# One scan over both sequences of a Mamba-2 mixer, and a projection split around a transpose

**Trace summary.** How to read it: one execution, slowest core, us unless ns; L and a number is a source line. 1 busy time by engine, 2 the same in 40 slices (tenths; PEclk the granted TensorE clock), 3 DMA queues, 4 the chain that set the end, 5 groups by cost and what they waited for, 6 DMA issues and landing times. The chain is left out here.

```text
span 2713.1 us, 63154 instructions
## 1 busy us (share of the span) xinstructions
PE 2415.5 (89%) x21026; PEld 1888.9 (70%) x21026; DVE 2139.1 (79%) x4214; ACT 1777.6 (66%) x3201; POOL 1631.4 (60%) x1450
## 2 busy tenths in 40 slices
PE   3537389999999999999999399999999999999997
PEld 3525367777777777777777377777777777777775
DVE  7775368887888788878888588887888788878886
ACT  2414267776777677777777477777777677767775
POOL 3127456665666666666666266666666666666664
PEclk9868689999999999999999799999999999999999
DMA  5839540000000000000000400000000000000001
GB/s 175 313 72 229 151 85 11 23 11 17 18 16 19 16 19 12 15 12 24 11 24 11 169 23 12 23 11 24 11 23 12 24 11 16 19 16 19 16 19 64
DMA packets 89563, 121.90 MB, mean 45 GB/s; under 512 B 12710, under 2 KB 62544, under 8 KB 88400
## 3 DMA queue, kind: packets, MB, share of 16 engines
q1 hardware_dynamic: 73196, 95.51, 10.9%
q0 software_dynamic: 10256, 13.11, 3.0%
q10 hardware_dynamic: 5780, 9.02, 1.1%
HBM read 83.38 MB, written 42.61 MB: 46 GB/s over the span
## 5 line engine op out<-in xcount | busy, mean ns | idle before, releaser
L1269 POOL TENSOR_TENSOR xdec<-xdt,gr 128x512 f32<-128x512 f32 x258 | 269.4, 1044 | 812.8 <-DVE xdt L1459 812.8
L1452 DVE SCALAR_TENSOR_TENSOR conv<-psX,gr,conv 128x256 f32<-128x256 f32 x1560 | 666.2, 477 | 69.1 <-ACT conv L1346 68.0
L1362 ACT ACTIVATE psSeg<-psSeg 128x512 f32<-128x512 f32 x520 | 302.7, 582 | 486.8 <-PE psSeg L1595 483.7
L1622 PEld LDWEIGHTS psYd<-xdt,dec 128*64 128x64 f32 x8192 | 262.0, 138 | 189.2 <-issue 189.2
L1466 DVE TENSOR_TENSOR dec<-psSeg,CBT_e 128x512 f32<-128x512 f32 x520 | 355.0, 683 | 26.3 <-ACT psSeg L1362 25.4
L1507 DVE TENSOR_TENSOR acc<-acc,psSO 128x256 f32<-128x256 f32 x258 | 108.2, 419 | 306.7 <-PE psSO L1657 306.7
L1286 POOL TENSOR_TENSOR y<-y,zs 128x512 f32<-128x512 f32 x256 | 329.4, 1287 | 20.1
L1283 POOL TENSOR_TENSOR y<-y,xt 128x512 f32<-128x512 f32 x256 | 330.5, 1291 | 0.0
L1622 PE MATMUL psYd<-xdt,dec 128*64 128x64 f32 x8192 | 298.1, 226 | 4.0 <-issue 4.0
L1346 ACT ACTIVATE conv<-psX,gr 128x256 f32<-128x256 f32 x520 | 278.3, 563 | 25.7 <-PE psX L1572 16.8
L1572 PE MATMUL psX<-xn_hi,wx_hi 128*128 128x260 f32 x1048 | 224.8, 296 | 65.7 <-issue 65.7
(11 more groups left out here) (264 smaller groups left out, 5488.7 us busy)
## 6 DMA issues: line engine op xcount, KB each, us to landing
wexp<-in_w_expert SPq DMA_DIRECT2D x32, 384.0 KB, 4.7
wst<-in_L_attn_W_in ACTq DMA_DIRECT2D x16, 512.0 KB, 3.6
wst<-in_L_attn_W_out SPq DMA_DIRECT2D x16, 512.0 KB, 3.9
wst<-in_L_attn_W_in SPq DMA_DIRECT2D x16, 512.0 KB, 3.6
gr<-grp_dram SPq DMA_DIRECT2D x18, 272.0 KB, 3.3
grp_dram<-grp SPq DMA_DIRECT2D x1, 4352.0 KB, 14.9
odd_dram<-zrow SPq DMA_DIRECT2D x1, 4224.0 KB, 26.5
segL<-acs_dram SPq DMA_DIRECT2D x264, 12.0 KB
```

The source lines that it names most:

```text
L1269: nc.gpsimd.tensor_tensor(xdec[n % 2][:, :, :], xdt[n % 2][:, :, :], per_head(n, 2), ALU.mult).then_inc(xdec_ok, 1)
L1362: nc.scalar.activation(psSeg[:, :, :], psSeg[:, :, :], ACT.Exp).then_inc(exp_ok, 1)
L1452: nc.vector.scalar_tensor_tensor(cacc[q % 2][:, j, :], x_bank(G, q, j)[:, k:k + SEG], const(q, j, k), cacc[q % 2][:, j, :], ALU.mult, ALU. ...
L1622: mm = nc.tensor.matmul(psYd[t0:t0 + P // 2, h, :], dec[(n // SG) % 2][:, n % SG, h, t0:t0 + P // 2], xdt[n % 2][:, h, :], start=True, sto ...
```

**Old kernel.**

- median of 3 runs: 2711.46 us
- the profiled execution's own time / its span: 2714.76 / 2713.1 us
- TensorE busy: 2415.5 us (89%)
- VectorE / ScalarE / GpSimd busy: 2139.1 (79%) / 1777.6 (66%) / 1631.4 (60%)
- mean granted TensorE clock: 0.958
- 384 to 1500 us (loop of the first scan): TensorE busy: 1087.88 of 1116 us
- 1560 to 2690 us (loop of the second): TensorE busy: 1103.69 of 1130 us
- 1510 to 1530 us: TensorE busy, DMA share: 0 us; 1.06 and 1.04

**Computes.**

```python
xn = layernorm(x)
zxbcdt = xn @ W_in                      # z 4096 | x 4096, B 128, C 128 | dt 64 (64 heads of 64)
x, Bt, Ct = silu(conv4(xBC) + conv_b)   # causal convolution of 4 taps along the sequence
# state space scan: Y = (C B^T * decay) (x dt)  +  C state_in * decay
y = (Y_diag + Y_off) + x * D
yf = y * silu(z)
yf = yf * rsqrt(mean(yf * yf, over all 4096 channels) + 1e-5) * norm_weight
out = x_in + yf @ W_out + moe(xn)       # the experts are finished before the scan (res_dram, odd_dram)
```

**Modification.**

`change` and the second call of `scan` are gone. One scan has 8 turns. Its middle turns (the last of the first sequence, the first of the second) and its last are written out, the others stay loops (three turns, two turns). During the last group of the first sequence the second's xn is loaded in 8 units through a ring of four new buffers and split by ScalarE and VectorE, and CT, Btok and CBT are replaced pair by pair as they come free. `acc` goes to DRAM (`acc_dram`) in pairs; in the next turn the sums of squares are closed, and each pair is reloaded with its residual, scaled and stored. The same ring and splitting serve the beginning of the first sequence, inside the scan's own block. In every step the first of z's three passes comes ahead of `turn_y`, the other two behind it.

```diff
-            for b in range(B):
-                with signals(nc) as sem:
-                    change(nc, sem, locals(), b)
-                with signals(nc) as sem:
-                    scan(nc, sem, locals(), b)
             with signals(nc) as sem:
-                change(nc, sem, locals(), B)
+                scan(nc, sem, locals())
+            with signals(nc) as sem:
+                finish(nc, sem, locals())
...
+    def turns(eng, step):
+        with eng.Fori(0, TURN_B - 1) as G:
+            for n in range(STEPS):
+                step(G, n, 0)
+        for G in (TURN_B - 1, TURN_B):
+            for n in range(STEPS):
+                step(G, n, G // TURN_B)
+        with eng.Fori(TURN_B + 1, TURNS - 1) as G:
+            for n in range(STEPS):
+                step(G, n, 1)
+        for n in range(STEPS):
+            step(TURNS - 1, n, 1)
...
+                    if isinstance(G, int) and G == TURN_B - 1:     # SyncE, per pair of steps
+                        if gl == 1:
+                            load_unit(1, k)
+                        if gl == 1 and k >= 2:
+                            load_pair(k - 2)
+                            keep_acc(k - 2)
...
+                    if isinstance(G, int) and G == TURN_B - 1 and n >= NC:       # ScalarE, even steps
+                        unit_high(1, n // 2 - NC // 2)
...
+                if isinstance(G, int) and G == TURN_B - 1 and n >= NC and even:  # VectorE
+                    unit_low(UNITS + n // 2 - NC // 2)
                 add_out(G, n)
+                if isinstance(G, int) and G == TURN_B:
+                    if n == 1:
+                        need(dve, sq_ok, at(G, 0) + 1)
+                        rstd(nc, v, 0, link, 0)
+                    if n == 4:
+                        dve.wait_ge(f_sqrt, 1)
+                        rstd(nc, v, 0, link, 1)
+                    if 8 <= n < 8 + NC:
+                        close(n - 8)
...
+            def begin_z(G, n):
+                if chunk(n) == 0:
+                    need(pe, wl_ok, 4 * group(G, n) + 2)
+                need(pe, z_ok, at(G, n))
+                z_passes(n, 0, 1)
+
+            def end_z(G, n):
+                z_passes(n, 1, 3).then_inc(z_mm, 1)
...
                 state(G, n)
+                begin_z(G, n + 2)
                 turn_y(G, n)
-                proj_z(G, n + 2)
+                end_z(G, n + 2)
```

More of the change, by code:

```diff
@@ L972, in stage_e @@
     TU = GT // 2
-    OUT_DONE = 4 * 16
     CREDIT = 4
@@ L984, in stage_e @@
         acc = sb("acc", [P, NC, HID])
+        ring = [sb(f"ring{i}", [P, 2 * HID]) for i in range(4)]
+        ve, rt, r0, r1 = (sb(f"f_{n}", [P, NC]) for n in ("ve", "rt", "r0", "r1"))
         wx = hi_lo("wx", [P, KT, GC])
@@ L1006, in stage_e @@
         with signals(nc) as whole:
-            o_out, rest_in = whole("o_out"), whole("rest_in")
-            for b in range(B):
-                with signals(nc) as sem:
-                    change(nc, sem, locals(), b)
-                with signals(nc) as sem:
-                    scan(nc, sem, locals(), b)
-            with signals(nc) as sem:
-                change(nc, sem, locals(), B)
[L1017 to L1028, removed]
+            o_out = [whole(f"o_out{i}") for i in range(3)]
@@ new lines, in stage_e, with rstd @@
+            with signals(nc) as sem:
+                scan(nc, sem, locals())
+            with signals(nc) as sem:
+                finish(nc, sem, locals())
+def rstd(nc, v, b, link, part):
+    ve, rt, r0, r1, ssq = (v[n] for n in ("ve", "rt", "r0", "r1", "ssq"))
+    if part == 0:
+        sums = ssq[:, b * (NG + 1) * NC:(b + 1) * (NG + 1) * NC].rearrange("p (g c) -> p c g", c=NC)
+        link(nc.vector.tensor_reduce(r1[:, :], sums, AX.X, ALU.add))
+        link(nc.vector.tensor_scalar(ve[:, :], r1[:, :], 1.0 / INTER, EPS, ALU.mult, ALU.add))
+    else:
+        link(nc.vector.reciprocal(r0[:, :], rt[:, :]))
+        link(nc.vector.tensor_tensor(r1[:, :], r0[:, :], r0[:, :], ALU.mult))
+        link(nc.vector.tensor_tensor(r1[:, :], r1[:, :], ve[:, :], ALU.mult))
+        link(nc.vector.tensor_scalar(r1[:, :], r1[:, :], -0.5, 1.5, ALU.mult, ALU.add))
+        link(nc.vector.tensor_tensor(r0[:, :], r0[:, :], r1[:, :], ALU.mult))
@@ L1034, in change @@
[L1034 to L1129, removed]
-                        nc.vector.tensor_tensor(xn[1][:, :, c0:c0 + TQ], stage[q], xn[0][:, :, c0:c0 + TQ], ALU.subtract).then_inc(xn_lo, 1)
-                    for t in range(GT):
-                        dve.wait_ge(w_hi, 2 * KT + t + 1)
-                        nc.vector.scalar_tensor_tensor(wo[lo][:, t, :], out_w(t), norm_w(t), wo[hi][:, t, :], ALU.mult, ALU.subtract).then_inc(xn_lo, 1)
@@ L1136, in scan, with _, link @@
-def scan(nc, sem, v, sq):
+    rows = lambda a, q: a[b * L + q * TQ:b * L + (q + 1) * TQ, :].rearrange("(c p) d -> p c d", p=P)
+    r_in = [sem(f"r_in{q}") for q in range(NQ)]
+    f_chain, f_sqrt, f_done = (sem(n) for n in ("f_chain", "f_sqrt", "f_done"))
+    with nc.Block() as block:
+        @block.sync
+        def _(sp):
+            for q in range(NQ):
+                sp.dma_start(res[q], rows(res_dram, q)).then_inc(r_in[q], 16)
+            for q in range(NQ):
+                sp.wait_ge(f_done, CQ * (q + 1))
+                sp.dma_start(rows(out_rows, q), res[q]).then_inc(o_out[2], 16)
+            sp.wait_ge(o_out[0], 16 * NC // 4)
+            sp.wait_ge(o_out[1], 16 * NC // 4)
+            sp.wait_ge(o_out[2], 16 * NQ)
+        @block.scalar
+        def _(act):
+            act.wait_ge(f_chain, 2)
+            nc.scalar.activation(rt[:, :], ve[:, :], ACT.Sqrt).then_inc(f_sqrt, 1)
+        @block.vector
+        def _(dve):
+            count = [0]
+            def link(ins):
+                count[0] += 1
+                ins.then_inc(f_chain, 1)
+                dve.wait_ge(f_chain, count[0])
+            rstd(nc, v, b, link, 0)
+            dve.wait_ge(f_sqrt, 1)
+            rstd(nc, v, b, link, 1)
+            for c in range(NC):
+                if c % CQ == 0:
+                    dve.wait_ge(r_in[c // CQ], 16)
+                a = res[c // CQ][:, c % CQ, :]
+                nc.vector.scalar_tensor_tensor(a, acc[:, c, :], r0[:, c:c + 1], a, ALU.mult, ALU.add).then_inc(f_done, 1)
@@ L1138, in scan @@
+def scan(nc, sem, v):
     (ident, ssq, xn, CT, Btok, CBT, acc, wx, wz, wo, wst, gr, segR, segL, cacc, xs, zs, dec, xt, xdt, xdec, S, Sd, y, yT, junk, flat,
-     psX, psZ, psT, psSO, psSeg, psYo, psYd, STEPS, TURNS, SEGS, HH, TU, CREDIT, OUT_DONE) = (v[n] for n in (
+     psX, psZ, psT, psSO, psSeg, psYo, psYd, STEPS, TURNS, SEGS, HH, TU, CREDIT, ring, ve, rt, r0) = (v[n] for n in (
          "ident ssq xn CT Btok CBT acc wx wz wo wst gr segR segL cacc xs zs dec xt xdt xdec S Sd y yT junk flat "
-         "psX psZ psT psSO psSeg psYo psYd STEPS TURNS SEGS HH TU CREDIT OUT_DONE").split())
@@ L1153, in scan @@
     xdec_ok, sd_ok, xD_ok, v2_ok, yf_ok, wl_ok = pool_sems = [s(n) for n in ("xdec_ok", "sd_ok", "xD_ok", "v2_ok", "yf_ok", "wl_ok")]
-    acc_zero = s("acc_zero")
+    acc_zero, cleared, rest_in, xh_ok, xl_ok, g0_hi, g0_lo, g0_out = (s(n) for n in (
+        "acc_zero", "cleared", "rest_in", "xh_ok", "xl_ok", "g0_hi", "g0_lo", "g0_out"))
+    f_chain, f_sqrt, f_done = (s(n) for n in ("f_chain", "f_sqrt", "f_done"))
+    acc_out = [s(f"acc_out{i}") for i in range(2)]
+    u_in = [s(f"u_in{i}") for i in range(4)]
+    pair_in = [s(f"pair_in{j}") for j in range(NC // 2)]
+    w0_in = [s(f"w0_in{i}") for i in range(6)]
+    UNITS, TURN_B = NC // 2, TURNS // B
     wst_k = wst[:, :].rearrange("p (k n) -> p k n", k=KT)
@@ L1174, in scan, with following @@
     heads = lambda a: a[:, 0:GC].rearrange("p (h d) -> p h d", h=GH)
-    ahead = lambda G: isinstance(G, int)
+    ahead = lambda G: isinstance(G, int) and G == 0
+    new_seq = lambda G, n: isinstance(G, int) and NC * 2 * TURN_B <= NC * 2 * G + n < NC * 2 * TURN_B + NC
+    unit = lambda a, m: a[:, :, KC - 1 + m * SEG:KC - 1 + (m + 1) * SEG]
+    ring_x = lambda m: ring[m % 4][:, :].rearrange("p (k t) -> p k t", k=KT)
+    kept = lambda j: ring[2 * (j % 2)][:, :].rearrange("p (c d) -> p c d", d=HID)
+    ring_r = lambda j: ring[2 * (j % 2) + 1][:, :].rearrange("p (c d) -> p c d", d=HID)
+    halves = [wst[:, 0:512], wst[:, 512:], flat(xdec[0]), flat(xdec[1]), flat(xdt[0]), flat(xdt[1])]
+    w0_parts = [[w[p][:, k, :] for p in (hi, lo)] for w in (wx, wz[0]) for k in range(KT)]
+    out_w = lambda t: halves[2 * KT + t // 2][:, (t % 2) * HID:(t % 2 + 1) * HID]
+    norm_w = lambda t: gr[0][:, 4 * GW + t * 6 + KC + 1:4 * GW + t * 6 + KC + 2]
+    def turns(eng, step):
[10 more added lines that the diff above has]
+            step(TURNS - 1, n, 1)
+    def following(G, n, sq):
+        g = 2 * G + n // NC + 1 - NG * sq
+        return 0 if isinstance(g, int) and g == NG else g
     def x_bank(G, q, j):
@@ L1216, in load_seg, with load_unit, load_pair, load_res @@
```

(218 more changed lines are left out.)

38 lines of the change are left out of this document (22 added, 16 removed).

**Predicted.** TensorE, busy 98% of both loops, was taken to set the pace, with no work that counts between them. Gains 60 + 32 + 4 + 3 less 4 made 95 us, so 2616 us, between 2594 and 2645.

**Effect.** Run time went down by 3.5%.

The kernel after takes 2616.68 us (median; 2613.55 to 2617.57) against 2710.72 us for the kernel before in the same comparison: a ratio of 0.9652, 95% interval 0.9641 to 0.9664. The profiled execution spans 2615.7 us.

The account below looks back on a forecast made before the run.

Parts of the forecast that it names:

- the second sequence's steps follow the first's at once: Between the two loops: of 61 us without counting TensorE work, less 0.6 us for products, nearly all goes, 60 us.
- drain, barriers, loads, splitting and filling all lie on the path: Between the loops, these fill the 61 us from the last output product to the second loop's first transpose.
- The wait of the transpose of y in odd steps: Odd steps, 0.86 against 1.20 us after the state product's start: at most 43 us over two scans, 32 taken.
- One statement of the forecast: Odd steps: a pass of z fits into the 0.34 us by which the transpose of y starts later than in even steps.
- The small terms: Loop jumps 4 us gained, first sequence started inside the scan's block 3 us gained, middle turns 4 us lost.
- The loops' jumps: Steps back in a loop cost TensorE up to 1.9 us each; six become three, 4 us less.
- The start of the first sequence inside the scan: Starting the first sequence inside the scan's block gives perhaps 3 us, an estimate without a row.
- the two middle turns: Splitting, closing and transfer waits given to ScalarE and VectorE there may be felt by TensorE: 4 us lost.
- the other engines have room: Inside both loops TensorE is busy 98% and sets the pace, while the other engines have room.
- The fear that the later transpose of y would hold up the output products: Even steps: 0.85 us more in each of 128, 109 us, about 2725 us; held improbable, slower given 0.02.

**Why the prediction came out right, and which of its terms did not.**

**The main cause: the second sequence's steps follow the first's at once.** The forecast put 60 us on this, and 61.7 were measured. (It read 61 us between the two rows it took this from; they stand 61.9 apart.) Before, 70.0 us lay between the last step of one sequence and the first of the next, after it 8.2 us, the length of an ordinary step. Joining the scans without the split of z took the kernel from 2710 to 2638.6 us. It was said that drain, barriers, loads, splitting and filling all lie on the path, and that holds; but they are not equal. With the two scans kept and the loads, the splitting and the closing between them left out, the kernel still took 2686.7 us and 48.4 us still passed. So 21.5 us were the data and 40 us the pipeline of the steps that had to be emptied and filled again, 29 of them the filling alone. Streaming the arrays in early is what permits the steps to run on; what its transfers and splitting took off the path was, with the closing, about a third.

**The wait of the transpose of y in odd steps.** In odd steps of the kernel before, the transpose of y waited for ScalarE's copy of x out of the shared PSUM tile, and the split puts a pass of z there. The forecast read 0.34 us per odd step from the distance of two starts, at most 43 us, and took 32. Measured: 28.6 us, as the difference of the steps' usual lengths taken over all steps, and 27 us as a kernel with the split alone (2683.1 us). The mechanism is shown and not only argued: with TensorE's order left alone and ScalarE's copy of x moved ahead of its silu, the kernel took 2683.7 us, the same gain. The view of waits shows this row over the whole kernel before:

```profile
PE psT L1638 <- ACT xt L1368: 18.0, 16, 1.1
```

The 16 waits all lie in the last step of a group, where no state product stands ahead of the transpose; for the other 112 odd steps the view shows nothing, since a matmul's modelled end stretches over a short wait. For those the distance of starts was the better reading. One statement of the forecast was wrong: a pass of z does not fit into 0.34 us. Where it was put ahead of the transpose in even steps, the distance from the state product grew from 0.86 to 1.32 us, so a pass is 0.46 us. It covers the wait whole and is work that has to be done anyway, which is why nearly all of the wait is gained. Most odd steps lost 0.3 us. With either edit (counted from 0 in a group of 16) step 9 kept its 8.95 us, steps 4 and 8 grew by 0.2 and 0.3 us, and step 10 lost 0.3: a part of the gain goes to other waits as soon as this one is gone. In the kernel after, TensorE's wait for VectorE's decay in step 8 is 0.45 us in place of 0.16, and in step 9 it waits 0.3 us for VectorE's state.

**The small terms: three sizes missed by a factor of about three, and two against one cancelled.** The loops' jumps were put at 4 us for three of six; 11.5 us were measured. The forecast priced only TensorE's wait ahead of the first transpose, up to 1.9 us and 5.3 us for the three jumps that it read, and took 4 for three; what follows that wait was left out. In the timeline of the kernel after, one jump looks like this:

```profile
630.68 0.71 PE L1813 MATMUL psSO<-wo_hi,yT_lo 128*128 128x256 f32 x4
633.44 1.11 PE L1759 MATMUL psT<-ident,xs 128*128 128x128 f32 x4 [2.04 <-issue]
634.48 1.76 PE L1778 MATMUL psYd<-xdt,dec 128*64 128x64 f32 x26
636.58 0.69 PE L1778 MATMUL psYd<-xdt,dec 128*64 128x64 f32 x6 [0.34 <-issue]
```

TensorE waits with no releaser shown, starts, stops again in the middle of `in_chunk`, and meanwhile its granted clock has fallen. The windows of the same kernel, with busy time of the five engines, then the granted clock as a share of 2.4 GHz, show half of it, 1.2 GHz, for 6.8 us:

```profile
633.40:640.20 6.80, 6.43 (x43) 4.41 (x44) 4.78 (x10) 2.45 (x6) 0.28 (x1) 0.50 0.02 4
640.20:660.00 19.80, 19.80 (x176) 15.81 (x175) 14.95 (x30) 13.55 (x25) 12.61 (x12) 1.00 0.16 44
```

In this kernel the two jumps of the first sequence cost 5.3 and 5.9 us beyond the usual steps, and the one of the second, behind which the clock did not fall, 3.4 us. With all turns written out the jumps' 14.5 us are gone and the kernel takes 2599.6 us, so the cost belongs to the jump and not to the beginning of a turn. That what TensorE waits for there are its own instructions is the likely reading; the traces show no fetches. The Trainium skill, Runtime: NRT & Kernel Launch, section Instruction fetch mechanics, says that prefetch is sequential and that a taken branch out of the resident pages stalls on a fetch of its target. By that rule written-out turns have no such stall, and the runs agree: 4.8 us went with each of the three jumps taken out.

The start of the first sequence inside the scan was put at 3 us, without a row, and gave 9.3: the first projection starts at 320.1 us in place of 333.3, and the filling behind it is 3.9 us longer. As the timelines have it, the first comes from units of 256 tokens that are split and used one by one, and the second from the splitting of the rest and of the output weights, which now falls into the filling; no run takes this apart. Kernels with the same stages ahead of the first step differ by up to 3.6 us in it, so the term is uncertain by a few us.

Against them, the two middle turns were put at 4 us and cost 12.6. The step of the reasoning that failed is that the other engines have room. They have it on average, but at the ends of a step TensorE waits for one particular product of theirs. Rows of VectorE, ScalarE and TensorE from the second sequence's steps 2 and 3 (counted from 0) show it: the sums of squares (L1021, L1022) stand in VectorE's order ahead of a decay that TensorE then waits 0.92 us for, and the root on ScalarE brings a table load of 1.28 us for itself and another for the function behind it, after which a silu of z is 0.63 us late:

```profile
1491.62 0.39 DVE L1021 TENSOR_REDUCE f_r<-ssq 128x16 f32<-128x144 f32 x1
...
1492.04 0.93 DVE L1022 TENSOR_SCALAR f_ve<-f_r 128x16 f32<-128x16 f32 x1
...
1494.54 0.39 PE L1749 MATMUL psSeg<-segR,segL 91*128 91x256 bf16 x2 [0.92 <-DVE dec L1564]
...
1498.49 1.28 ACT L1472 ACT_TABLE_LOAD   x1
...
1500.53 1.28 ACT L1425 ACT_TABLE_LOAD   x1
...
1505.29 0.73 PE L1728 MATMUL psZ<-wz_hi,xn_hi 128*128 128x512 f32 x2 [0.63 <-ACT zs L1421]
```

Steps 2, 3 and 5 cost 3.8 us in this way, and the sixteen closings on VectorE, at 0.66 us each, make up 7.0 more; with the closings cut to 8 columns, which still cost 0.4 us each, 3.9 of the 7.0 went. The remaining 1.8 us lie in the first sequence's last turn, where the next one's units are split; they were not taken apart.

The sum of the forecast was 95 us and the measured one 97 in the profiles and 94 in the medians. It came out because the two large terms were read from the distance of starts and hit within 2 and 4 us; the 32 us of the second was a choice below the 43 of the reading, without a row for the difference. The small ones missed by -7.5, -6.3 and +8.6 us, and that they nearly cancel is luck. The fear that the later transpose of y would hold up the output products of the even steps, by 0.85 us each, did not come true: the transpose came 0.46 us later there, and most even steps kept their 8.71 us.

**What to carry to other kernels.**

Where a software pipeline is run twice, count its filling and draining beside the loads: here they were, with the barriers, 40 of 62 us. Leaving out the loads did not remove them; letting the steps of the second run follow those of the first did. Read a short wait of TensorE from the distance of starts, in a kind of step that has it and one that has not, and then ask which engine could simply do the awaited thing earlier: one exchanged pair of lines on ScalarE was worth as much as splitting the projection. An engine that is idle a fifth of the time still delays the one that sets the pace, if the added work stands ahead of what that one waits for next. Putting it behind is the thing to try; no run here did.

**What the runs showed of the hardware.**

A jump back in the loop of 32 steps cost TensorE a stall of 1.6 to 2.1 us in the kernels before and after, in five of their nine jumps a second one of 0.3 to 1.5 us about 3 us later, and behind seven of the nine its granted clock fell to 0.5 for 3.4 or 6.8 us. A jump cost 2.7 to 5.9 us in these two kernels, and nothing when the code was written out.

A table load on ScalarE took 1.28 us, and the next function started right behind it:

```profile
1499.90 0.60 ACT L1384 CAST wz_hi<-wst 128x512 fp32r<-128x512 f32 x1
1500.53 1.28 ACT L1425 ACT_TABLE_LOAD   x1
1501.82 0.58 ACT L1425 ACTIVATE psSeg<-psSeg 128x512 f32<-128x512 f32 x1
```

The Trainium skill, ScalarE: Activation LUTs, section What ACT_TABLE_LOAD costs, has the same 1283 ns for the load and adds a drain of about 1380 ns to each switch. In this trace the load at 1500.53 ends at 1501.81 and the exponential starts at 1501.82, and ahead of it the preceding cast had ended at 1500.50; the measured cost of the switch is 1.3 us.

An instruction of VectorE (`scalar_tensor_tensor`) on 8 columns took 0.36 and 0.40 us where the same on 256 columns took 0.66: cutting its width by 32 saved less than half.
